# Value products of two key-tile groups per head, and the order of x, residual and power around them, in an attention and FP4 feed-forward kernel

## The chip, the core and the metric

The kernel runs on one core of a Trainium2 chip. The metric is the time of one execution on the device in microseconds (us), the median of several runs. TensorE (PE) multiplies matrices, VectorE (DVE), ScalarE (ACT) and GpSimd (POOL) work element by element, SyncE (SP) issues the transfers. Each engine runs its own instructions in order and waits for the others by semaphores.

## What is computed

For 8 batches of 1024 rows of width 128 the reference computes a pre-normalised latent attention with 8 heads and then a feed-forward block whose operands are rounded to FP4 in blocks of 16:

```python
c_q = h_t @ W_DQ + b_DQ
c_kv = h_t @ W_DKV + b_DKV
...
scores = jnp.einsum('bhsd,bhtd->bhst', q, k) * scale
attn = jax.nn.softmax(scores, axis=-1)
o = jnp.einsum('bhst,bhtd->bhsd', attn, v_c)
...
return o @ W_O + b_O
```

```python
gate = fp4_linear(x, w_gate)
y = fp4_linear(x, w_up)
h = jax.nn.silu(gate) * y
return fp4_linear(h, w_down)
```

The result is `x + attention(layernorm(x))`, and on top of it the feed-forward block of its layernorm.

## The kernel before, in words

The program is written out by hand, engine by engine, with `wait_ge` on semaphores; no scheduler moves anything. The outer loop runs over the 8 batches, the next over the 8 heads of a batch. A head has 8 steps `d` = 0 to 7, one for each tile of 128 keys, and each step handles two halves `u = 2d` and `2d + 1` of 512 queries.

In each step PE first does two score matmuls (`score`, L1274), one for each half, into two PSUM banks in turn. A score into a bank waits until ACT's exponential (`exponentials`, L676) of two halves earlier has read that bank. Then come two probe matmuls (`probe`, L1257) for a head some 1.5 heads ahead; they find the row maxima that the softmax subtracts. The first, from `kk_diff`, goes to ACT (`above_half`, L626), the second, from `kk`, together with ACT's result to DVE (`probe_max`, L867). So ACT does three operations of 128x512 in each step, in the order even exponential, `above`, odd exponential, and DVE one `probe_max`, which PE's second probe of the next step waits for.

What else PE does stands behind the probes of one of the eight steps:

- The probabilities times the values. Queries 0 to 639 go through f16 high and low parts (`split_values`, L1288 and L1290: ten matmuls of 65 columns for each key tile; the low parts come from POOL, L568 and L570). Queries 640 to 1023 go through f32 matmuls whose stationary side has 64 columns (`whole_values`, L1302). An f32 matmul is two passes on PE. Even key tiles write PSUM rows 0 to 63, odd ones rows 64 to 127. The tables `F_TILES`, `P_TILES` and `P_TILES_NEXT` say in which step which key tiles are done; the last tiles of a head are done in the next head's first steps. In the last of those, DVE moves the f32 sums (`move_context`, L894), PE turns them (`turn_values`, L1308) and DVE normalises (`normalize_whole`).
- The feed-forward block of earlier row tiles, in stages one head apart: `turn_context` (L1314) and `attention_out` (L1321), DVE's `residual` and `statistics2`, the standard deviation's power on POOL (`inverse_std2`, L551), `normalize_x2`, the FP4 rounding on DVE (class `Quantizer`, L312 to L349; `store_quantized` writes the tile `wide_q` and frees the semaphore `quantized`), `turn_xq` (L1327; ACT copies its result, L648), `gate_product` and `up_product` (L1331, L1334), `turn_hq` (L1339), `down_out` (L1345), and DVE's `add_out` (L962).
- The projections of the next batch (`project_keys`, `project_cq`, `project_values`, `project_kk`); `kk_slot` gives the steps 0 and 2 of heads 0, 1, 2, 5, 6 and 7 their `project_kk`.

`prob` is a ring of six key tiles: ACT's exponential of a key tile waits until both value products of the tile six before are done (`split_used`, `whole_used`).

## Time and profile before

| what | us |
|---|---|
| median of 3 runs | 1435.72 (1435.37 to 1436.45) |
| the profiled execution, its own time | 1433.31 |
| span in its profile | 1431.5 |
| PE busy | 1315.4 (92%) |
| DVE busy | 1081.5 (76%) |
| ACT busy | 1021.0 (71%) |
| POOL busy | 931.3 (65%) |

The profile shows one execution, and its span is 1.8 us shorter than that execution's time. A PE row lasts until its result is written, so the rows of successive matmuls overlap: what a matmul occupies is read from the start of one row to the start of the next. An f32 matmul has two records.

### The profile page before, as it was taken

Reading aid. Unit: us, or ns where it says so; the run is one execution under the profiler, and the core shown is the slowest. Engines: PE = TensorE matmul, PEld = TensorE weight load, DVE = VectorE, ACT = ScalarE, POOL = GpSimd, SP = SyncE. Lnnn points to the kernel's source line nnn. Section 1 sums busy time; section 2 is a strip of 40 time slices with the busy share of each in tenths; the row PEclk is TensorE's granted clock in tenths of the full one; section 3 lists DMA queues with packets and bytes.
Section 4 is the critical chain, followed back from the end, with each engine's and each line's share of the span. In section 5 each row is a group of like instructions: output and inputs, shape, how many; then the busy total and the mean of one; then the engine's idle time right before and its main releaser. Section 6 shows DMA issues by size and latency. Waiting matters only on the chain.

```text
span 1431.5 us, 32151 instructions
## 1 busy us (share of the span) xinstructions
PE 1315.4 (92%) x10401; PEld 857.4 (60%) x10401; DVE 1081.5 (76%) x2981; ACT 1021.0 (71%) x2147; POOL 931.3 (65%) x1695
## 2 busy tenths in 40 slices
PE   6589999999999999999999999999999999999645
PEld 4255665666666665666666665666656666666333
DVE  3266676887887888887887878887888878887665
ACT  3268777887778777887778777887778777777211
POOL 3057677776776777767676777766777677778210
PEclk8669999999999999999999999999999999999886
DMA  2211011102110111102110111102110111000000
GB/s 76 68 36 31 8 54 42 28 22 59 49 34 22 47 42 39 40 7 60 49 36 22 46 41 39 39 6 60 48 36 9 45 47 41 17 10 9 11 15 10
DMA packets 58654, 50.08 MB, mean 35 GB/s; under 512 B 15621, under 2 KB 43078, under 8 KB 58488
## 3 DMA queue, kind: packets, MB, share of 16 engines
q1 hardware_dynamic: 58488, 48.03, 11.9%
q8 instruction: 84, 1.38, 0.4%
q14 instruction: 82, 0.67, 0.2%
HBM read 10.04 MB, written 4.19 MB: 10 GB/s over the span
## 4 chain that ended last, share of the span: by engine, by line
PE 80%; DVE 7%; ACT 5%; issue 4%; POOL 2%; SPq 1%; DMA 0%; ACTq 0%; DVEq 0%; POOLq 0%
PE scores_ps L1274 18%; PE rowmax_ps L1257 15%; PE values_ps L1302 12%; PE values_ps L1288 5%; PE values_ps L1290 5%; PE miscA L1345 3%; PE miscA L1331 3%; PE values_ps L1308 2%; PE miscB L1334 2%; PE miscB L1321 2%; DVE pair_max L867 1%; ACT prob L676 1%; POOL prob_lo L568 1%; PE miscB L1339 1%; ACT xq_t L648 1%
## 5 line engine op out<-in xcount | busy, mean ns | idle before, releaser
L568 POOL TENSOR_TENSOR prob_lo<-prob 128x256 f16<-128x256 f32 x1024 | 624.1, 630 | 389.5 <-ACT above L626 384.4
L676 ACT ACTIVATE prob<-scores_ps 128x512 f32<-128x512 f32 x1024 | 610.7, 600 | 234.0 <-PE scores_ps L1274 231.0
L867 DVE CUSTOM_DVE_ANT_0 pair_max<-rowmax_ps,above 128x512 f32<-128x512 f32 x512 | 352.5, 689 | 177.5 <-ACT above L626 159.3
L1274 PE MATMUL scores_ps<-cq,kk 100*128 100x512 f32 x1024 | 396.6, 463 | 17.7 <-ACT prob L676 11.7
L626 ACT ACTIVATE above<-rowmax_ps 128x512 f32<-128x512 f32 x512 | 303.3, 592 | 20.9 <-PE rowmax_ps L1257 19.9
L1274 PEld LDWEIGHTS scores_ps<-cq,kk 100*128 100x128 f32 x1024 | 172.9, 191 | 144.2 <-ACT prob L676 67.4
L570 POOL TENSOR_TENSOR prob_lo<-prob 128x128 f16<-128x128 f32 x512 | 236.5, 462 | 4.5 <-ACT prob L676 4.5
L1257 PE MATMUL rowmax_ps<-kk,cq 98*128 98x512 f32 x512 | 211.3, 413 | 14.3 <-DVE row_max L867 14.2
L1302 PE MATMUL values_ps<-prob,c_full 128*64 128x384 f32 x1024 | 222.8, 514 | 0.0
L1257 PE MATMUL rowmax_ps<-kk_diff,cq 98*128 98x512 f32 x512 | 207.9, 406 | 8.5 <-DMA kk_diff<-stage_hi 8.2
L1288 PEld LDWEIGHTS values_ps<-cval,prob 128*128 128x128 bf16 x2560 | 169.0, 100 | 29.0 <-issue 19.3
L1288 PE MATMUL values_ps<-cval,prob 128*128 128x65 f16 x2560 | 182.7, 194 | 1.0 <-POOL prob_lo L570 0.7
L1290 PE MATMUL values_ps<-cval,prob_lo 128*128 128x65 f16 x2560 | 181.4, 193 | 0.0
L1290 PEld LDWEIGHTS values_ps<-cval,prob_lo 128*128 128x128 f16 x2560 | 163.5, 98 | 4.8 <-issue 4.6
L1257 PEld LDWEIGHTS rowmax_ps<-kk,cq 98*128 98x128 f32 x512 | 99.2, 194 | 55.6 <-DVE row_max L867 33.5
L1257 PEld LDWEIGHTS rowmax_ps<-kk_diff,cq 98*128 98x128 f32 x512 | 98.9, 193 | 27.2 <-issue 9.0
L1302 PEld LDWEIGHTS values_ps<-prob,c_full 128*64 128x64 f32 x1024 | 50.8, 135 | 77.7 <-issue 41.2
L551 POOL TENSOR_TENSOR rstd<-var_eps,minus_half 128x1 f32<-128x1 f32 x64 | 38.3, 599 | 47.6 <-DVE var_eps L925 47.6
L349 DVE TENSOR_TENSOR wide_q<-quant 128x480 f32<-128x480 f32 (+2 forms) x66 | 62.7, 951 | 0.4
L1345 PEld LDWEIGHTS miscA<-wdown_t,hq_t 128*128 128x128 f32 x324 | 40.2, 190 | 32.3 <-issue 32.3
L1308 PEld LDWEIGHTS values_ps<-both_halves,ctx_t 128*128 128x128 f32 x384 | 53.0, 192 | 7.3 <-DVE ctx_t L894 2.0
L1345 PE MATMUL miscA<-wdown_t,hq_t 128*128 128x128 f32 x324 | 50.5, 292 | 0.0
(207 smaller groups left out, 1772.9 us busy)
## 6 DMA issues: line engine op xcount, KB each, us to landing
kk<-stage_hi SPq DMA_DIRECT2D x128, 66.0 KB
kk<-stage_hi SPq DMA_DIRECT2D x128, 64.0 KB
kk<-stage_lo SPq DMA_DIRECT2D x128, 64.0 KB
kk_diff<-stage_hi SPq DMA_DIRECT2D x64, 66.0 KB
x_in<-in_L_attn_h_t_dram SPq DMA_DIRECT2D x8, 512.0 KB, 4.3
x_res<-in_L_attn_h_t_dram SPq DMA_DIRECT2D x64, 64.0 KB, 1.9
out_dram<-y SPq DMA_DIRECT2D x64, 64.0 KB
cq<-cq SPq DMA_DIRECT2D x8, 392.0 KB
```

What stands on the lines that cost most here:

```text
L568: pool.tensor_tensor(prob_lo[:, r, part], prob[:, r, part], prob_hi[:, r, part], ALU.subtract)
L570: pool.tensor_tensor(prob_lo[:, r, HALF:HALF + SPLIT], prob[:, NRING + r, 0:SPLIT], prob_hi[:, NRING + r, 0:SPLIT], ALU.subtract).then_inc ...
L626: nc.scalar.activation(above[:, j % 2, :], rowmax_ps[0][:, :], ACT.Relu).then_inc(above_ready, 1)
L676: nc.scalar.activation(prob[:, u % 2 * NRING + tile % NRING, :], scores_ps[u % 2][:, :], ACT.Exp).then_inc(prob_ready, 1)
L867: nc.vector.tensor_tensor_reduce(out=pair_max[:, :], in0=rowmax_ps[1][:, :], in1=above[:, j % 2, :], scale=1.0, scalar=LOWEST, op0=ALU.add ...
L1257: mm(rowmax_ps[second][:, :], cq[par][0][0:QK, j * P:(j + 1) * P], kk[h][0:QK, cols(1)] if second else kk_diff[h][:, :], start=True, stop= ...
L1274: mm(to[:, :], kk[h][:, t * P:(t + 1) * P], cq[par][h % 2][:, cols(half)], start=True, stop=True)\
L1288: mm(to, prob_hi[:, slot, at * P:(at + 1) * P], cval[par][:, t, 0:CW], start=(t == 0 and s == 0), stop=False, skip_group_check=True)
L1290: last = mm(to, prob_lo[:, r, s * P:(s + 1) * P], cval[par][:, t, 0:CW], start=False, stop=(t == NT - 1), skip_group_check=True)
L1302: mm(values_ps[1][k * FW:(k + 1) * FW, 0:HALF - SPLIT], c_full[par][:, t, :], prob[:, r, SPLIT:], start=(t < 2), stop=(t >= NT - 2)).then_ ...
L1308: last = mm(values_ps[1][:, k * FW:k * FW + W], ctx_t[:, k * P:(k + 1) * P], both_halves[:, :], start=True, stop=True)
L1345: last = mm(dst[:, 0:D], hq_t[0:m, t * P:(t + 1) * P], wdown_t[0:m, t, :], start=(t == 0), stop=(t == NIK - 1))
```

## The change

It does six things.

1. `whole_values` has two groups of four key tiles for each head: key tiles 0 to 3 in step 5, tiles 4 to 7 in step 2 of the next head. Before, there were four groups of two (steps 5 and 7, and steps 0 and 2 of the next head).
2. `split_values` of tiles 2 to 4, which stood in step 6, is divided: tiles 2 and 3 in step 6, tile 4 in step 7.
3. In step 1 `turn_xq` stands ahead of the 30 f16 matmuls of tiles 5 to 7, not behind them. The wait for ACT's copy of it at the end of step 1 is left only where step 1 writes the same bank again.
4. In step 2 `attention_out` stands behind the f32 matmuls for all heads; DVE's `residual` and `statistics2` move behind `move_context`.
5. POOL's power stands ahead of the low parts of key tile 4, not behind them.
6. On DVE the rounding's addition stands ahead of `add_out`, and the values' bias addition is parted from the making of their halves, which moves from head 5 to head 6 (`split_halves`).

```diff
-    F_TILES = {4: (0, 2), 6: (2, 5)}
-    P_TILES = {5: (0, 2), 7: (2, 4)}
-    P_TILES_NEXT = {0: (4, 6), 2: (6, 8)}
+    F_TILES = {4: (0, 2), 6: (2, 4), 7: (4, 5)}
+    P_TILES = {5: (0, 4)}
+    P_TILES_NEXT = {2: (4, 8)}
@@ POOL, batch
+                        if u == 8 and in_stage(b, h, 1):
+                            inverse_std2(n - NT)
                         pool.wait_ge(prob_ready, NSTEP * n + u + 1)
...
-                        if u == 8 and in_stage(b, h, 1):
-                            inverse_std2(n - NT)
@@ DVE, split_values of the next batch, in two
-                chain_c.link(nc.vector.tensor_tensor(full, cp, bias_c[:, :].unsqueeze(1).to_broadcast([P, NT, DC]),
-                                                     ALU.add))
+                nc.vector.tensor_tensor(full, cp, bias_c[:, :].unsqueeze(1).to_broadcast([P, NT, DC]),
+                                        ALU.add).then_inc(c_moved, 1)
+
+            def split_halves(b, par):
+
+                chain_c.begin(dve, b)
+                dve.wait_ge(c_moved, b + 1)
+                full = c_full[par][:, :, 0:DC]
@@ DVE, batch
+                    if h == 6 and not last:
+                        split_halves(b + 1, nxt)
...
-                    if s1:
-                        residual(*tile_of(b, h, 1), STEADY[1])
-                        statistics2(h, i)
                     if low[1]:
                         kk_low(*low[1])
...
                     if before:
                         move_context(n - 1)
                     if s1:
+                        residual(*tile_of(b, h, 1), STEADY[1])
+                        statistics2(h, i)
                         chain_v.wait()
...
                     reduce_probe(7)
+                    if s1:
+                        q.add()
                     if s3:
                         add_out(*tile_of(b, h, 3), STEADY[6])
                     if s1:
-                        q.add()
                         q.subtract()
@@ PE, batch
                                 if h == 6:
+                                    pe.wait_ge(c_moved, b + 2)
+                                if h == 7:
                                     pe.wait_ge(c_ready, b + 2)
...
                         if d == 1:
-                            if behind:
-                                split_values(*behind, F_NEXT, NT, before)
                             if in_stage(b, h, 4):
                                 pe.wait_ge(y_ready, i - 2)
                             if s2:
                                 turn_xq(i - 1, STEADY[2])
+                            if behind:
+                                split_values(*behind, F_NEXT, NT, before)
                         if d == 2:
                             if s1 and h == 0:
                                 turn_context(b - 1, h, nxt, STEADY[0])
-                            if s1 and h > 0:
-                                for k in range(2):
-                                    attention_out(i, STEADY[1], k)
...
-                            if s2:
+                            if s2 and (slots[1] or not last and h in (3, 4)):
                                 pe.wait_ge(xq_t_ready, i)
...
-                        if d == 2 and s1 and h == 0:
+                        if d == 2 and s1:
                             for k in range(2):
                                 attention_out(i, STEADY[1], k)
```

PE, head 2 of a middle batch before, from behind the 30 f16 matmuls of step 1 to step 2's end. L1327 is `turn_xq`, L1314 `turn_context`, L1274 the scores, L1257 the probes, L1321 `attention_out`, L1302 `whole_values`:

```order
L1327 MATMUL miscA<-ident,wide_q 128x128 [waits quantized,y_ready]
L1314 MATMUL miscB<-ident,context 128x128 [waits values_used0,kk_hi_ready]
L1314 MATMUL miscB<-ident,context 128x128
L1274 MATMUL scores_ps<-cq_0,kk 128x512 [waits prob_ready,xq_t_ready]
L1274 MATMUL scores_ps<-cq_0,kk 128x512 [waits prob_ready]
L1257 MATMUL rowmax_ps<-kk_diff,cq_0 128x512 [waits above_ready]
L1257 MATMUL rowmax_ps<-kk,cq_0 128x512 [waits probe_reduced]
L1321 MATMUL miscB<-wvo,context_t 128x128 [waits ctx_t_ready]
L1321 MATMUL miscB<-wvo,context_t 128x128
L1302 MATMUL values_ps<-prob,c_full 64x384 [waits prob_ready]
L1302 MATMUL values_ps<-prob,c_full 64x384
```

The same head after the change, from step 0's projection to the start of the f16 matmuls in step 1 (lines are nine higher in the changed file: L1336 is `turn_xq`, L1283 the scores, L1266 the probes):

```order
L1247 MATMUL miscB<-key_diff,absorb 66x512 [waits diff_ready,xn_t_ready]
L1283 MATMUL scores_ps<-cq_0,kk 128x512 [waits prob_ready] x2
L1266 MATMUL rowmax_ps<-kk_diff,cq_0 128x512 [waits above_ready]
L1266 MATMUL rowmax_ps<-kk,cq_0 128x512 [waits probe_reduced]
L1336 MATMUL miscA<-ident,wide_q 128x128 [waits quantized,y_ready]
L1297 MATMUL values_ps<-cval,prob 128x65 [waits prob_lo_ready]
L1299 MATMUL values_ps<-cval,prob_lo 128x65
```

Step 0 holds no value product any more, and the wait for `quantized` now stands ahead of the f16 matmuls. The rest of step 1 and step 2 of that head (L1311 is `whole_values`, L1330 `attention_out`):

```order
L1323 MATMUL miscB<-ident,context 128x128 [waits values_used0,kk_hi_ready]
L1323 MATMUL miscB<-ident,context 128x128
L1283 MATMUL scores_ps<-cq_0,kk 128x512 [waits prob_ready] x2
L1266 MATMUL rowmax_ps<-kk_diff,cq_0 128x512 [waits above_ready]
L1266 MATMUL rowmax_ps<-kk,cq_0 128x512 [waits probe_reduced]
L1311 MATMUL values_ps<-prob,c_full 64x384 [waits prob_ready]
L1311 MATMUL values_ps<-prob,c_full 64x384 x3
L1330 MATMUL miscB<-wvo,context_t 128x128 [waits ctx_t_ready]
L1330 MATMUL miscB<-wvo,context_t 128x128
```

The score at step 1's end no longer waits for `xq_t_ready`, and four f32 tiles stand together ahead of `attention_out`.

DVE, from step 7's `probe_max` (L867) to the next head's first rounding result, before (L962 is `add_out`, L340 and L345 the rounding's addition and subtraction, L349 `store_quantized`):

```order
L867 ISA pair_max,row_max<-rowmax_ps,above 128x512
L867 ISA row_max 128x1
L962 TENSOR_TENSOR y<-miscA,x 128x128
L340 SCALAR_TENSOR_TENSOR quant<-quant 128x480
L345 TENSOR_TENSOR quant<-quant 128x480
L867 ISA pair_max,row_max<-rowmax_ps,above 128x512
L867 ISA row_max 128x1
L349 TENSOR_TENSOR wide_q<-quant 128x480
```

and after the change (L873 is `probe_max`, L341, L346 and L350 the rounding, L968 `add_out`):

```order
L873 ISA pair_max,row_max<-rowmax_ps,above 128x512
L873 ISA row_max 128x1
L341 SCALAR_TENSOR_TENSOR quant<-quant 128x480
L968 TENSOR_TENSOR y<-miscA,x 128x128
L346 TENSOR_TENSOR quant<-quant 128x480
L873 ISA pair_max,row_max<-rowmax_ps,above 128x512
L873 ISA row_max 128x1
L350 TENSOR_TENSOR wide_q<-quant 128x480
```

The addition and `add_out` have changed places; `store_quantized` still stands behind step 0's `probe_max`.

## Rows read from the trace of the kernel before

**Rows 1.** The page: busy time by engine, and the chain's shares by engine.
```profile
PE 1315.4 (92%) x10401; PEld 857.4 (60%) x10401; DVE 1081.5 (76%) x2981; ACT 1021.0 (71%) x2147; POOL 931.3 (65%) x1695
...
PE 80%; DVE 7%; ACT 5%; issue 4%; POOL 2%; SPq 1%; DMA 0%; ACTq 0%; DVEq 0%; POOLq 0%
```

**Rows 2.** Timeline of PE, batch 3, head 6, steps 0 and 1: start us, us, instruction, [idle].
```profile
665.84 0.40 PE L1257 MATMUL rowmax_ps<-kk_diff,cq 98*128 98x512 f32 x1
...
667.99 0.40 PE L1257 MATMUL rowmax_ps<-kk_diff,cq 98*128 98x512 f32 x1
...
669.39 0.31 PE L1327 MATMUL miscA<-ident,wide_q 128*128 128x128 f32 x1
669.53 0.38 PE L1314 MATMUL miscB<-ident,context 128*128 128x128 f32 x2
...
670.63 0.40 PE L1257 MATMUL rowmax_ps<-kk_diff,cq 98*128 98x512 f32 x1
```

**Rows 3.** Timeline of PE, the same head, step 2 to the start of step 5.
```profile
671.63 0.87 PE L1302 MATMUL values_ps<-prob,c_full 128*64 128x384 f32 x4
...
673.00 0.40 PE L1257 MATMUL rowmax_ps<-kk_diff,cq 98*128 98x512 f32 x1
...
673.47 0.76 PE L1331 MATMUL miscA<-wgu_t,xq_t 128*128 128x352 f32 x2
674.07 0.75 PE L1334 MATMUL miscB<-wgu_t,xq_t 128*128 128x352 f32 x2
...
677.33 0.39 PE L1257 MATMUL rowmax_ps<-kk_diff,cq 98*128 98x512 f32 x1
```

**Rows 4.** Timeline of PE, the same head, steps 6 and 7, and head 7's first probe.
```profile
679.58 0.40 PE L1257 MATMUL rowmax_ps<-kk_diff,cq 98*128 98x512 f32 x1
...
681.71 0.39 PE L1257 MATMUL rowmax_ps<-kk_diff,cq 98*128 98x512 f32 x1
...
683.16 0.93 PE L1345 MATMUL miscA<-wdown_t,hq_t 128*128 128x128 f32 x6
683.85 0.71 PE L1274 MATMUL scores_ps<-cq,kk 100*128 100x512 f32 x2
684.40 0.39 PE L1257 MATMUL rowmax_ps<-kk_diff,cq 98*128 98x512 f32 x1
```

**Rows 5.** Timeline of PE, batch 0, head 2, step 3, which holds nothing else.
```profile
122.56 0.40 PE L1257 MATMUL rowmax_ps<-kk_diff,cq 98*128 98x512 f32 x1
...
124.15 0.50 PE L1274 MATMUL scores_ps<-cq,kk 100*128 100x512 f32 x1 [0.48 <-ACT prob L676]
124.49 0.39 PE L1257 MATMUL rowmax_ps<-kk_diff,cq 98*128 98x512 f32 x1
```

**Rows 6.** Timeline of DVE, batch 3, head 7, steps 0 and 1.
```profile
685.60 0.68 DVE L867 CUSTOM_DVE_ANT_0 pair_max<-rowmax_ps,above 128x512 f32<-128x512 f32 x1
...
686.21 1.08 DVE L349 TENSOR_TENSOR wide_q<-quant 128x480 f32<-128x480 f32 x1
```

**Rows 7.** Timeline of PE, batch 3, head 5, the starts of steps 0, 2 and 3, and the gate.
```profile
644.90 0.40 PE L1257 MATMUL rowmax_ps<-kk_diff,cq 98*128 98x512 f32 x1
...
650.35 0.39 PE L1257 MATMUL rowmax_ps<-kk_diff,cq 98*128 98x512 f32 x1
...
652.77 0.40 PE L1257 MATMUL rowmax_ps<-kk_diff,cq 98*128 98x512 f32 x1
...
653.42 0.86 PE L1331 MATMUL miscA<-wgu_t,xq_t 128*128 128x352 f32 x2
```

**Rows 8.** Timeline of PE, batch 3, head 3, step 2 and the second score behind it.
```profile
609.52 0.40 PE L1257 MATMUL rowmax_ps<-kk_diff,cq 98*128 98x512 f32 x1
...
612.52 0.50 PE L1274 MATMUL scores_ps<-cq,kk 100*128 100x512 f32 x1 [0.71 <-ACT prob L676]
```

**Rows 9.** Waits of PE, whole span: who, for whom, us in total, times, longest.
```profile
PE rowmax_ps L1257 <- DVE row_max L867: 14.2, 22, 1.6
```

**Rows 10.** Waits of DVE, whole span, the same columns.
```profile
DVE wide L929 <- POOL rstd L551: 32.1, 53, 1.3
```

More of the change, by code:

```diff
@@ L255, in mla_fp4_ffn_kernel @@
         c_projected, c_ready = sem("c_projected"), sem("c_ready")
-        chain_ln, chain_c = Chain(sem("chain_ln"), 4), Chain(sem("chain_c"), 2)
+        chain_ln, chain_c = Chain(sem("chain_ln"), 4), Chain(sem("chain_c"), 1)
+        c_moved = sem("c_moved")
         kk_projected, kk_hi_ready = sem("kk_projected"), sem("kk_hi_ready")
@@ L838, in split_values @@
             def split_values(b, par, src):
-                chain_c.begin(dve, b)
                 dve.wait_ge(c_projected, b + 1)
@@ L1139, in _ @@
             split_values(0, 0, scores_ps[0])
+            split_halves(0, 0)
             kk_low(0, 3)
@@ L1536, in _ @@
             all_batches(batch)
-            whole_values(B - 1, H - 1, *P_TILES_NEXT[0], 1)
             split_values(B - 1, H - 1, F_NEXT, NT, 1)
```

## The prediction

> **What bounds the kernel now.** The page first: PE is busy 92% of the span and holds 80% of the chain [rows 1], so PE's order is what counts, and every other engine only where PE waits for it. The page's average does not tell where that is, so I went to PE's timeline, step by step. A step is taken from the start of one kk_diff probe to the next. In head 6 of batch 3 steps 0 and 1 take 670.63 - 665.84 = 4.79 us [rows 2], step 2 2.37, steps 3 and 4 4.33 [rows 2, 3], step 5 2.25, step 6 2.13 and step 7 2.69 [rows 3, 4]. The reader is to see that the starts follow without idle, apart from three things.
>
> First, a step has a floor. Step 3 of an early head holds only two scores and two probes, four matmuls of some 0.23 us, yet takes 124.49 - 122.56 = 1.93 us, and its second score waits 0.48 for an exponential [rows 5]. The loop is: probe, ACT's `above`, ACT's odd exponential, next odd score, next probe. A step with less than 1.93 us of PE work gains nothing by being made lighter. Second, step 1 of head 6 ends with a wait: its last transposes start at 669.53 and step 2 at 670.63, 1.10 later [rows 2], where two transposes, two scores and no wait would take 0.17 + 0.55. Third, PE waits for DVE's maxima, 22 times, 14.2 us in all [rows 9]; these lie mostly in heads 0 and 7.
>
> **The change, part by part (head 6).** *Two pairs of f32 tiles become one four.* Two passes of 352 columns take 674.07 - 673.47 = 0.60 us, so two of 384 take 0.65. A pair has four passes in a row of 0.87 us [rows 3], less than four times 0.325, so two tiles run side by side and a pair streams for 0.65. What the pair costs: step 0 is 2.15 long [rows 2] and holds five other matmuls of 0.23, so 0.99 is left, 0.34 over the streaming, for getting into the 64-column form and out of it. A group of four then costs 0.99 + 0.65 = 1.64, and each merger spares 0.34 of PE's work; the bounds are 0.65 (the second pair only streams) and 0.99 (it pays entry again), and I take 0.65, since the row's own second passes follow without a new entry.
>
> The Trainium skill, TensorEngine Tiling (Array Packing), section Tiling Modes, says that changing the tiling mode, unlike changing the tile, drains TensorE. By that rule alone the change would give 0.34 twice a head, which is the first rival below; the 0.34 agrees with a drain, but the rule does not see what the emptied steps wait for.
>
> *Steps 2 and 5* each hold one pair more: 2.37 + 0.65 = 3.02 and 2.25 + 0.65 = 2.90. In step 2 `attention_out` only changes places with the f32 tiles. The odd exponential of step 2 now waits for tile 4's product, some 0.5 later than before; behind it stand the other half of the group and `attention_out`, and the score that needs it comes later still, so I cost that at nothing (0.1 if the cover fails).
>
> *Step 7* loses its pair and gets ten f16 matmuls. Thirty take 669.39 - 667.99 less two probes, 0.93 [rows 2], so ten take 0.31. `down_out` takes 0.69 behind a pair, 0.10 of it its exposed weight load [rows 4]: two probes 0.47, `down_out` and its end 0.67, f16 0.31, and 0.55 from the first score to the next probe [rows 4] make 2.00, against 2.69 (some 0.1 of that was a wait for DVE).
>
> *Step 6* loses ten f16 matmuls, but in head 6 it sits at the chain turn_max, ACT's copies, two exponentials, which moves with step 5: it stays at 2.13 [rows 4]. Bounds 1.83 and 2.13.
>
> *Steps 0 and 1.* Emptied, step 0 has 1.16 of PE work and falls on the floor of 1.93, not lower. That is not even what decides. `turn_xq` now stands ahead of the f16 matmuls and needs `quantized`, and DVE writes that behind step 0's `probe_max`, whose input comes from ACT. In the row DVE's `store_quantized` ends at 686.21 + 1.08, that is 2.89 after step 0's start at 684.40 [rows 4, 6]. This distance is set by step 0 itself, so it stays. PE would be at `turn_xq` 1.93 + 0.47 = 2.40 after that start, and so waits about half a microsecond with 30 f16 matmuls, the scores and the probes queued behind it. Steps 0 and 1 then take 2.89 + 0.06 to be told + 0.18 for the turn with its weight load + 0.93 f16 + 0.17 two transposes + 0.55 = 4.78 against 4.79. What the merger and the wait for ACT's copy give is spent on the wait for DVE. DVE's own work from step 7's `probe_max` (addition, `add_out`, subtraction) ends about 3.2 after step 7's start, and step 0's `probe_max` could start 2.00 + 1.2 after it [rows 4, 6]: it just fits, with no slack.
>
> Sum for head 6: 4.78 + 3.02 + 4.33 + 2.90 + 2.13 + 2.00 = 19.16 against 18.56, **+0.60**.
>
> *The other heads of a batch*, against eight times 0.60 = 4.80. Heads 1, 5 and 7 have two projections more: steps 0 and 1 took 650.35 - 644.90 = 5.45 [rows 7] and become 4.78 + 0.46 = 5.24, -0.6 for the three. In heads 1, 4, 5 and 7 the gate of step 3 starts 0.65 behind the probe, 0.47 in head 6 [rows 7, 3], because DVE's low part stands behind `residual`; with `residual` moved that wait goes, with its exposed load 0.28 each, -1.1. In heads 1 to 5 step 6 holds a projection or transposes and lies over its floor, so ten f16 matmuls less give 0.30 each, while step 7 has no DVE wait to lose: -1.0 together. Head 3's step 2 waits for ACT until its second score at 3.00 us [rows 8], which covers the second pair: -0.65. Head 0: no transposes in step 1 and a covered wait in step 2, -0.5. The waits for DVE in heads 0 and 7, about 1.4 a batch [rows 9], go: step 5 is longer, and POOL's power comes earlier, which removes DVE's wait for it, 53 times, 32.1 us [rows 10]; PE feels only the part in rows 9, so the power is not costed twice: -1.4. In heads 3 and 4 DVE comes to step 7 late, after the projections' low parts, and the slack is used up: +0.5. Sum: 4.80 - 0.6 - 1.1 - 1.0 - 0.65 - 0.5 - 1.4 + 0.5 = **about 0.05 for a batch**, 0.3 for six.
>
> *The first batch* has no feed-forward work, and steps 0, 3 and 7 are on the floor either way: the pairs added to steps 2 and 5 count where those steps don't wait already, at most 1.3 a head, and step 0 gives back at most 0.5 where it has projections; I take +2.4. *The last batch* has no projections behind head 2, so heads 3 to 6 have step 0 on the floor before too: +0.83 each; heads 0 to 2 +0.8 together, the end without probes -0.8: +3.3.
>
> Total: 0.3 + 2.4 + 3.3 = **+6**. The profiled execution took 1433.3, its span 1431.5; 1439.3 for it, and as the median of the runs is 2.4 higher, **1441.7**. A measurement of this kernel can tell about 0.2%, 2.9 us, from no change.
>
> **The rivals.**
>
> *Faster, by the drains.* If neither floor nor `quantized` held PE, the mergers would give 0.68 in each of 63 heads, 43 us, 1393. For it: PE is 92% busy. Against: rows 5 and 6, both measured distances. Chance 0.06.
>
> *Somewhat faster.* The wait for `quantized` is shorter than worked out, by 0.2 in the 55 heads that have it, because the addition ahead of `add_out` lets DVE begin step 0 sooner: -11, 1431. Against: step 0's `probe_max` waits for ACT then, not for DVE. Chance 0.19.
>
> *Slower, DVE has no slack.* Each tenth by which DVE comes later to step 0's `probe_max` is added to `turn_xq`, and nothing behind it gives it back. At 0.3 in 55 heads 16 us more than the forecast, 1458. For it: the fit has no margin, and step 7 shrinks by 0.69. It decides from 0.1 on. Chance 0.18.
>
> *The four tiles don't join*, each pair pays entry: 0.34 twice in 63 heads on top, 1485. Against: the second passes in rows 3. Chance 0.03.
>
> **How the numbers follow.** The forecast has 0.54, and by its unknowns (0.05 in each of four steps, 55 heads) reaches from 1433 to 1451. Taking in most of the second and third rival, the range is 1428 to 1457. Faster by over 0.2%: 0.06 + 0.16 + 0.03 = 0.25; within: 0.03 + 0.14 = 0.17; slower: 0.58.
>
> **What would show it.** Right: step 0 at 1.9 us with its second score waiting for ACT; PE idle ahead of `turn_xq`, about half a microsecond, released by DVE's L350; steps 2 and 5 0.65 longer, step 7 2.0; no DVE wait for POOL's power. Wrong: `turn_xq` without a wait, or step 0 near 1.2, would break the middle part; a group of four that takes 2.0 the first.

## The result and the profile after

The changed kernel takes 1481.95 us (median of 6 runs, 1479.84 to 1491.82) against 1436.09 for the kernel before beside it: 1.0324 times as long, 95% interval 1.0293 to 1.0356. The forecast was 1441.7 with a range of 1428 to 1457, so the sign was right and the size was not.

The page of the changed kernel, busy time by engine and the chain's shares by engine, answers to [rows 1]:

```profile
PE 1316.6 (89%) x10401; PEld 887.5 (60%) x10401; DVE 1091.3 (74%) x2981; ACT 1020.1 (69%) x2147; POOL 946.6 (64%) x1695
...
PE 59%; DVE 23%; issue 8%; ACT 7%; SPq 1%; POOL 1%; DMA 1%; ACTq 0%; DVEq 0%; POOLq 0%
```

PE does as much as before in a longer span. DVE holds 23% of the chain, 7% before: work that PE had covered has come onto the path. Waits of PE, whole span, changed kernel (who, for whom, us in total, times, longest), and one of DVE's below:

```profile
PE scores_ps L1283 <- ACT prob L677: 40.6, 108, 0.7
PE miscA L1336 <- DVE wide_q L350: 27.8, 53, 0.5
...
PE rowmax_ps L1266 <- DVE row_max L873: 9.7, 22, 0.9
...
DVE wide L935 <- POOL rstd L552: 0.7, 1, 0.7
```

The first row was 11.7 us in 21 waits before: the emptied step 0 now ends with a wait for an exponential. The second row is new: `turn_xq` waits for DVE's `store_quantized` in 53 heads, 0.52 each. The last is what is left of the 32.1 us of [rows 10].

Taken step by step as in the prediction (from one kk_diff probe to the next, summed over eight heads, mean of batches 1 to 6; e1, e7 and e11 are experiments below), us for each batch:

| step | 0 | 1 | 2 | 3 | 4 | 5 | 6 | 7 | batch |
|---|---|---|---|---|---|---|---|---|---|
| before | 17.50 | 23.93 | 20.73 | 18.05 | 17.89 | 18.24 | 21.91 | 21.63 | 159.88 |
| changed | 15.43 | 30.06 | 25.60 | 16.86 | 17.91 | 23.27 | 18.96 | 17.36 | 165.44 |
| e1 | 15.45 | 24.79 | 26.08 | 16.86 | 17.91 | 23.28 | 18.95 | 17.62 | 160.93 |
| e7 | 15.44 | 21.62 | 26.07 | 16.88 | 17.90 | 23.28 | 19.20 | 17.22 | 157.61 |
| e11 | 17.55 | 24.68 | 20.83 | 18.05 | 17.89 | 23.28 | 19.21 | 17.46 | 158.96 |

The loss is in step 1, +6.13 a batch. Steps 0 and 1 together grew by 4.06, where -0.6 was forecast. Steps 2 and 5 grew and steps 3, 6 and 7 shrank, and head 0 has 1.14 of step 2's 4.87. Timeline of PE, changed kernel, batch 3, head 2, from step 7 of head 1 to the start of step 3 (start us, us, instruction, [idle before]); it answers to [rows 2]:

```profile
596.29 0.39 PE L1266 MATMUL rowmax_ps<-kk_diff,cq 98*128 98x512 f32 x1
...
598.25 0.40 PE L1266 MATMUL rowmax_ps<-kk_diff,cq 98*128 98x512 f32 x1
...
599.85 0.50 PE L1283 MATMUL scores_ps<-cq,kk 100*128 100x512 f32 x1 [0.48 <-ACT prob L677]
600.19 0.40 PE L1266 MATMUL rowmax_ps<-kk_diff,cq 98*128 98x512 f32 x1
600.63 0.50 PE L1266 MATMUL rowmax_ps<-kk,cq 98*128 98x512 f32 x1
601.68 0.30 PE L1336 MATMUL miscA<-ident,wide_q 128*128 128x128 f32 x1 [0.54 <-DVE wide_q L350]
...
603.43 0.39 PE L1266 MATMUL rowmax_ps<-kk_diff,cq 98*128 98x512 f32 x1
603.66 0.39 PE L1266 MATMUL rowmax_ps<-kk,cq 98*128 98x512 f32 x1
603.98 1.51 PE L1311 MATMUL values_ps<-prob,c_full 128*64 128x384 f32 x8
...
606.43 0.40 PE L1266 MATMUL rowmax_ps<-kk_diff,cq 98*128 98x512 f32 x1
```

The first line is the start of head 1's step 7, the second that of step 0. Step 0 is 1.94 and ends with the wait for ACT, and step 2 is 3.00 with four tiles in one row: both as forecast. But step 1's second probe comes 0.44 behind the first in place of 0.23, and `turn_xq` 3.43 after step 0's start, where 2.95 was forecast: the wait is as long as forecast and begins later. Step 1 lasts 3.24, not 2.85. DVE and POOL beside it:

```profile
597.50 0.69 DVE L873 CUSTOM_DVE_ANT_0 pair_max<-rowmax_ps,above 128x512 f32<-128x512 f32 x1
...
598.12 1.08 DVE L341 SCALAR_TENSOR_TENSOR quant<-quant 128x480 f32<-128x480 f32 x1
599.12 0.28 DVE L968 TENSOR_TENSOR y<-miscA,x 128x128 f32<-128x128 f32 x1
599.32 0.65 DVE L346 TENSOR_TENSOR quant<-quant 128x480 f32<-128x480 f32 x1
599.90 0.68 DVE L873 CUSTOM_DVE_ANT_0 pair_max<-rowmax_ps,above 128x512 f32<-128x512 f32 x1
...
600.50 1.03 DVE L350 TENSOR_TENSOR wide_q<-quant 128x480 f32<-128x480 f32 x1
...
597.50 1.18 POOL L571 TENSOR_TENSOR prob_lo<-prob 128x256 f16<-128x256 f32 x2 [0.24 <-ACT above L627]
598.64 0.81 POOL L573 TENSOR_TENSOR prob_lo<-prob 128x128 f16<-128x128 f32 x1
599.45 1.56 POOL L571 TENSOR_TENSOR prob_lo<-prob 128x256 f16<-128x256 f32 x2
```

and the same stretch of the kernel before, batch 3, head 6's step 7:

```profile
684.13 0.29 DVE L962 TENSOR_TENSOR y<-miscA,x 128x128 f32<-128x128 f32 x1 [0.55 <-PE miscA L1345]
684.34 0.65 DVE L340 SCALAR_TENSOR_TENSOR quant<-quant 128x480 f32<-128x480 f32 x1
685.02 0.66 DVE L345 TENSOR_TENSOR quant<-quant 128x480 f32<-128x480 f32 x1
...
682.87 1.19 POOL L568 TENSOR_TENSOR prob_lo<-prob 128x256 f16<-128x256 f32 x2
684.02 0.40 POOL L570 TENSOR_TENSOR prob_lo<-prob 128x128 f16<-128x128 f32 x1
685.59 1.19 POOL L568 TENSOR_TENSOR prob_lo<-prob 128x256 f16<-128x256 f32 x2 [1.17 <-ACT above L626]
```

Before, DVE had waited 0.55 for `down_out` and its addition began when POOL's low part was nearly done; the addition took 0.65. After, step 7 is 0.6 to 0.7 shorter in most heads, and the addition begins 0.62 after the start of POOL's low part, not 1.47 after it, and takes 1.08. So `probe_max` of step 0 begins 599.90 - 598.25 = 1.65 after the step, 1.20 before [rows 4, 6]. Over batches 1 to 6 the medians are 0.71 and 1.08 for the addition, and 1.27 and 1.61 for `probe_max`.

Some heads lose more. In head 6 of the same batch PE stands 0.55 ahead of `turn_xq` until 684.75, and the next stretches of the windows view (bounds, busy us of PE, weight loads, DVE, ACT and POOL, granted clock, DMA), against head 2's in the last row, read:

```profile
685.40:686.50 1.10, 1.10 (x24) 1.10 (x22) 0.00 (x0) 0.00 (x0) 1.10 (x4) 0.50 0.25 76
686.50:687.40 0.90, 0.90 (x7) 0.81 (x5) 0.63 (x3) 0.18 (x1) 0.27 (x1) 0.50 0.24 75
601.70:602.70 1.00, 1.00 (x31) 0.99 (x32) 0.44 (x2) 0.28 (x2) 1.00 (x3) 1.00 0.26 78
```

A granted clock of 0.50 is the lower of TensorE's two levels, 1.2 of 2.4 GHz. 24 matmuls are counted in 1.1 us there, 31 in 1.0 at full clock. Step 1 of this head is 4.54 long; in batches 2 and 4 to 6, at full clock, 3.22 to 3.24. In batches 1 to 7 the clock falls in step 1 of ten heads; before, in none. Nine of the ten falls begin behind this wait; one (batch 1, head 2) begins ahead of it and is there in e1 too.

### The profile page after: what moved, and what is told of

Same layout as the page of the kernel before. It is cut to its first block, busy times and chain, and to the rows that moved or that the text cites. A ratio compares the mean times of both kernels' runs of the same rounds, so it can differ in the third digit from the quotient of the medians.

```text
span 1479.9 us, 32141 instructions
## 1 busy us (share of the span) xinstructions
PE 1316.6 (89%) x10401; PEld 887.5 (60%) x10401; DVE 1091.3 (74%) x2981; ACT 1020.1 (69%) x2147; POOL 946.6 (64%) x1695
## 4 chain that ended last, share of the span: by engine, by line
PE 59%; DVE 23%; issue 8%; ACT 7%; SPq 1%; POOL 1%; DMA 1%; ACTq 0%; DVEq 0%; POOLq 0%
PE scores_ps L1283 11%; PE values_ps L1311 11%; PE rowmax_ps L1266 10%; DVE pair_max L873 6%; DVE quant L341 4%; DVE wide_q L350 4%; PE values_ps L1297 4%; PE values_ps L1299 4%; ACT above L627 3%; PE values_ps L1317 2%; PE miscB L1330 2%; PE miscA L1340 2%; PE miscB L1343 2%; ACT prob L677 2%; DVE quant L331 2%
## 5 line engine op out<-in xcount | busy, mean ns | idle before, releaser
L571 POOL TENSOR_TENSOR prob_lo<-prob 128x256 f16<-128x256 f32 x1024 | 628.7, 634 | 418.0 <-ACT above L627 410.8
L873 DVE CUSTOM_DVE_ANT_0 pair_max<-rowmax_ps,above 128x512 f32<-128x512 f32 x512 | 352.1, 688 | 222.0 <-ACT above L627 203.8
L1283 PE MATMUL scores_ps<-cq,kk 100*128 100x512 f32 x1024 | 414.5, 468 | 43.2 <-ACT prob L677 40.6
L1283 PEld LDWEIGHTS scores_ps<-cq,kk 100*128 100x128 f32 x1024 | 179.6, 194 | 130.6 <-ACT prob L677 92.1
L573 POOL TENSOR_TENSOR prob_lo<-prob 128x128 f16<-128x128 f32 x512 | 252.7, 494 | 7.2 <-ACT prob L677 7.2
L1266 PE MATMUL rowmax_ps<-kk,cq 98*128 98x512 f32 x512 | 215.7, 421 | 11.0 <-DVE row_max L873 9.7
L1266 PE MATMUL rowmax_ps<-kk_diff,cq 98*128 98x512 f32 x512 | 209.5, 409 | 8.5 <-DMA kk_diff<-stage_hi 8.2
L1297 PE MATMUL values_ps<-cval,prob 128*128 128x65 f16 x2560 | 196.3, 196 | 2.7 <-POOL prob_lo L573 2.4
L1299 PE MATMUL values_ps<-cval,prob_lo 128*128 128x65 f16 x2560 | 195.4, 196 | 0.0
L1311 PE MATMUL values_ps<-prob,c_full 128*64 128x384 f32 x1024 | 194.2, 501 | 0.0
L1297 PEld LDWEIGHTS values_ps<-cval,prob 128*128 128x128 bf16 x2560 | 182.5, 102 | 19.6 <-issue 9.5
L1299 PEld LDWEIGHTS values_ps<-cval,prob_lo 128*128 128x128 f16 x2560 | 171.1, 99 | 6.1 <-issue 4.6
L1266 PEld LDWEIGHTS rowmax_ps<-kk,cq 98*128 98x128 f32 x512 | 100.1, 195 | 66.0 <-DVE row_max L873 45.5
L1311 PEld LDWEIGHTS values_ps<-prob,c_full 128*64 128x64 f32 x1024 | 62.5, 137 | 91.1 <-issue 74.7
L1266 PEld LDWEIGHTS rowmax_ps<-kk_diff,cq 98*128 98x128 f32 x512 | 99.8, 195 | 24.7 <-issue 9.0
L341 DVE SCALAR_TENSOR_TENSOR quant<-quant 128x480 f32<-128x480 f32 (+3 forms) x73 | 66.4, 909 | 0.3
L350 DVE TENSOR_TENSOR wide_q<-quant 128x480 f32<-128x480 f32 (+2 forms) x66 | 62.1, 942 | 0.4
L891 DVE TENSOR_REDUCE ctx_sum<-values_ps 128x160 f32<-128x320 f32 x64 | 31.4, 491 | 37.3 <-PE values_ps L1299 37.3
```

What stands on the lines that cost most here:

```text
L341: self.chain.mark(nc.vector.scalar_tensor_tensor(out=self.a, in0=self.a, scalar=TIES_DOWN, in1=self.b, op0=ALU.mult, op1=ALU.add))
L350: return nc.vector.tensor_tensor(self.dst, self.blocks(self.a), self.spread(self.scale), ALU.mult)
L571: pool.tensor_tensor(prob_lo[:, r, part], prob[:, r, part], prob_hi[:, r, part], ALU.subtract)
L573: pool.tensor_tensor(prob_lo[:, r, HALF:HALF + SPLIT], prob[:, NRING + r, 0:SPLIT], prob_hi[:, NRING + r, 0:SPLIT], ALU.subtract).then_inc ...
L873: nc.vector.tensor_tensor_reduce(out=pair_max[:, :], in0=rowmax_ps[1][:, :], in1=above[:, j % 2, :], scale=1.0, scalar=LOWEST, op0=ALU.add ...
L1266: mm(rowmax_ps[second][:, :], cq[par][0][0:QK, j * P:(j + 1) * P], kk[h][0:QK, cols(1)] if second else kk_diff[h][:, :], start=True, stop= ...
```

## The experiments

"Before" beside the experiments took 1438 to 1442 us, so ratios are compared.

**e1: `turn_xq` behind the f16 matmuls again.**
```diff
-                            if s2:
-                                turn_xq(i - 1, STEADY[2])
                             if behind:
                                 split_values(*behind, F_NEXT, NT, before)
+                            if s2:
+                                turn_xq(i - 1, STEADY[2])
```


> The changed kernel with turn_xq behind the 30 f16 matmuls again, all other parts kept. Theory (the loss is PE standing ahead of turn_xq, with everything of step 1 queued behind it): PE reaches turn_xq 1.93 + 0.47 + 0.93 = 3.33 us after step 0's start, later than the 3.24 at which DVE's store_quantized ends, so the wait of 27.8 us in 53 times is gone and with it the ten stretches in which the granted clock fell to half behind that wait. Step 1 of head 2 falls from 3.23 to about 2.3, of heads 1, 5 and 7 from 3.67 to about 3.1, of heads 3 and 4 from 4.1 to about 3.5: 5.7 us a batch and about 15 us for the clock, 1426 us (1418 to 1434). Rival (the groups of four, or DVE's late arrival at the probe maxima, hold the time whatever stands ahead): step 1 stays over 3 us in head 2, 1455 to 1475.

Measured 1451.3, ratio 1.0084 (1.0051 to 1.0117). The wait and the nine falls of the clock are gone and 2.4% of the 3.2% with them. But 1426 was too low: step 1's second probe still waits for DVE (0.42 behind the first in head 2), so that head's step 1 is 2.51, not 2.3, and head 0 gains nothing in steps 1 and 2 together, 6.97 in batch 3 against 6.98 in the changed kernel.

**e2: PE kept at work during the wait.**
```diff
                             if s2:
+                                for _ in range(5):
+                                    tr(STEADY[2][:, 0:P], ident[:, :], ident[:, :])
                                 turn_xq(i - 1, STEADY[2])
```


> The changed kernel with five transposes of the identity into turn_xq's bank (overwritten by turn_xq at once) ahead of turn_xq, some 0.09 us each, so that PE works through most of its wait of 0.54 us instead of standing. Nothing becomes available earlier. Theory (part of the loss, some 15 us, is the granted clock, which falls to half for 3.41 us behind that idle time in ten heads): the ten stretches disappear, every step keeps its length where the clock was full, and the time is about 1467 us (1462 to 1473). Rival (the falls have another origin, or only mark disturbed places): the time stays within 3 us of the changed kernel's, or grows by up to 5 us if the five take longer than the wait.

Measured 1469.78, ratio 1.0204 (1.0175 to 1.0232). Of the ten falls only the one of batch 1, head 2 is left, and head 2's step 1 in batch 3 nearly keeps its length, 3.17. Nothing was available earlier. The difference is 1.0324 - 1.0204 = 1.2%, about 17 us, and not all of it is the clock: heads that ran at full clock in both got 0.07 shorter too, for a reason that stays open. The low clock itself cost the nine heads 1.3 to 1.6 each in steps 1 and 2, against the same heads or like ones at full clock, about 14 us in all.

**e3: the tables alone on the kernel before.**
```diff
-    F_TILES = {4: (0, 2), 6: (2, 5)}
-    P_TILES = {5: (0, 2), 7: (2, 4)}
-    P_TILES_NEXT = {0: (4, 6), 2: (6, 8)}
+    F_TILES = {4: (0, 2), 6: (2, 4), 7: (4, 5)}
+    P_TILES = {5: (0, 4)}
+    P_TILES_NEXT = {2: (4, 8)}
...
-            whole_values(B - 1, H - 1, *P_TILES_NEXT[0], 1)
```


> The kernel before with the new tables alone: two groups of four f32 tiles for each head and key tile 4 in step 7; all orders on PE, DVE and POOL as before. Theory (the tables cost little by themselves: step 0 falls to its floor of 1.93, steps 2 and 5 grow by 0.65, step 7 shrinks by 0.7 and step 6 by 0.3 in heads 1 to 5; PE reaches turn_xq at 3.33 us, after DVE's late 3.24): between 0 and +1 us a batch, with first and last batch 1444 us (1437 to 1450), no idle time ahead of turn_xq. Rival (the tables alone carry the loss, by DVE or by the f32 groups): 1465 or more. Second rival (the mergers spare 0.34 twice a head and nothing waits): 1400 to 1420.

Measured 1460.53, ratio 1.0149 (1.0117 to 1.0181), between the theory and its first rival. Step 0 gives 2.06 a batch and step 1 takes 2.16 back: step 0's `probe_max` begins 1.60 (median) after the step here too, and the wait for ACT's copy at the end of step 1 is left, 2.92 for head 2's step 1 against 2.51 in e1. Head 0's step 2 grows by 1.19. Step 3 of heads 1, 4, 5 and 7 loses 0.27 to 0.31 although `residual` is not moved.

**e4: part 3 alone on the kernel before** (the `turn_xq` lines of the change, and its wait for ACT's copy).

> The kernel before with part 3 alone: turn_xq ahead of the 30 f16 matmuls, and the wait for ACT's copy at the end of step 1 only where the bank is written again; pairs of f32 tiles as before. Theory (turn_xq ahead costs the distance from PE's arrival to the end of store_quantized, 2.91 us after step 0's start; step 0 is 2.15 to 2.40 long in six heads, so the wait is 0.1 to 0.35 there and 0.5 in heads 3 and 4; the wait for ACT's copy that goes is worth 0.4): no change in heads 2 and 6, -0.2 in 1, 5 and 7, +0.2 in 3 and 4, and perhaps some falls of the clock in heads 3 and 4: 1436 us (1431 to 1445). Rival (turning ahead costs 0.4 or more in each head whatever the tables are): 1455 or more.

Measured 1441.97, ratio 1.0016 (0.9996 to 1.0036): no change, with the signs by head as expected: steps 0 and 1 together +0.22 and +0.30 in heads 3 and 4, -0.16 to -0.20 in 1, 5 and 7, +0.07 and -0.02 in 2 and 6. So `turn_xq` ahead costs nothing on balance while step 0 holds a pair; where the step is on its floor even with the pair, in heads 3 and 4, it costs 0.2 to 0.3.

**e5: DVE's rounding one step earlier, in the changed kernel.**
```diff
                         normalize_x2(h, i)
+                        largest(i, q)
...
-                        largest(i, q)
                         q.scales()
                         q.invert()
                         q.divide()
+                        q.exponents()
...
+                    add_first = last or h not in (3, 4, 5)
...
-                        q.exponents()
                         q.steps()
+                        if add_first:
+                            q.add()
...
-                    if s1:
+                    if s1 and not add_first:
                         q.add()
```


> The changed kernel with DVE's rounding started one step earlier, nothing left out: the block maxima in step 4, the exponents in step 5, the addition in step 6 (in heads 3 to 5 of all batches but the last it stays in step 7), so that step 7 holds add_out and the subtraction alone. Theory (DVE is late, because step 7 shrank from 2.69 to 1.99 us with the same DVE work in it: step 0's probe_max begins 1.60 us after the step's start where it began 1.20 to 1.27 before, and store_quantized and turn_xq follow it): probe_max begins at 1.2 to 1.3 in most heads, store_quantized ends at 2.9 in place of 3.24, the wait ahead of turn_xq falls from 0.52 to about 0.2 and the clock's falls behind it disappear: 0.33 in some 45 heads and 15 us, 1450 us (1442 to 1458). Rival (probe_max of step 0 waits for ACT's loop, as the forecast had it, so DVE's earlier end changes nothing): 1478 to 1486, store_quantized still at 3.24.

Measured 1470.2, ratio 1.0228 (1.0201 to 1.0255), half of what was expected. `probe_max` does begin at 1.20 and `store_quantized` ends at 2.90 (medians), and head 2's step 1 falls to 2.86, the forecast's 2.85. The wait stays at 25.2 us, since PE now comes earlier too: that is the half microsecond of the forecast. Heads 4, 5 and 6, which follow those whose addition stayed in step 7, gain nothing against their steps at full clock, and the clock still falls in head 4 of six batches.

**e6, e7 and e8: the rounding of e5 on e1 (e6), the same with key tile 5 in step 0 (e7), and that rounding on the kernel before (e8).** e7 differs from e6 by
```diff
                             if slots[0]:
                                 project_kk(*slots[0], slots[0][0] % 2)
+                            if behind:
+                                split_values(*behind, F_NEXT, F_NEXT + 1, before)
...
-                                split_values(*behind, F_NEXT, NT, before)
+                                split_values(*behind, F_NEXT + 1, NT, before)
```


> The kernel with turn_xq behind the f16 matmuls (e1) and the same earlier rounding. Theory: in e1 the second probe of step 1 came 0.42 behind the first and not 0.23, and the f16 matmuls 0.34 behind that, since it waited for step 0's probe_max; with DVE early step 1 loses 0.2 to 0.3 in most heads, and step 7 of head 3 its 0.5: 12 to 16 us under e1's 1451, 1437 us (1431 to 1443). Rival (DVE's lateness costs nothing once turn_xq stands behind the f16 matmuls): 1448 to 1454.

> e6 with the ten f16 matmuls of key tile 5 moved from step 1 to step 0, behind its projection. Step 0 has 1.16 us of PE work in a floor of 1.93 (1.62 in heads 1, 5 and 7), so 0.31 fits into it. Theory (the group of four empties a step that cannot become shorter; filled again, the mergers pay): step 0 stays at 1.93, step 1 is 0.25 to 0.31 shorter in 50 to 56 heads, 15 us under e6, about 1422 us (1414 to 1430), below the kernel before. Rival (step 1 then waits for store_quantized or ACT instead): within 4 us of e6.

> The control: the kernel before with the earlier rounding alone, pairs and orders as before. Theory (before, step 7 is 2.6 long and DVE is not late, so starting it earlier has little to give; it may cost where POOL's power, which the kernel before has behind the low parts, holds the normalisation and now the block maxima of step 4): 1432 to 1442 us, about no change. Rival (earlier rounding is a gain by itself, whatever the groups): 1425 or less, and the gain of e6 and e7 would have to be put down to it.

e6: 1442.33, ratio 1.0024 (1.0004 to 1.0044). e7: 1424.4, ratio 0.9914 (0.9891 to 0.9937), faster than the kernel before. e8: 1459.53, ratio 1.0152 (1.0123 to 1.018). By itself the earlier rounding is a loss: steps 6 and 7 grow by 2.16 and 0.88 a batch, and PE's waits for DVE's maxima go from the 14.2 us of [rows 9] to 23.3. So what e6 and e7 gain is not the rounding's own. In e8 POOL's power still stands behind the low parts, and DVE waits 32.2 us for it; the kernel before with both the power and the rounding earlier was not run, so their joint share in e7 is open. Head 2's steps 0 and 1 in e7:

```profile
578.58 0.39 PE L1269 MATMUL rowmax_ps<-kk_diff,cq 98*128 98x512 f32 x1
...
579.27 0.20 PE L1300 MATMUL values_ps<-cval,prob 128*128 128x65 f16 x1
...
580.52 0.40 PE L1269 MATMUL rowmax_ps<-kk_diff,cq 98*128 98x512 f32 x1
580.75 0.40 PE L1269 MATMUL rowmax_ps<-kk,cq 98*128 98x512 f32 x1
...
581.60 0.30 PE L1339 MATMUL miscA<-ident,wide_q 128*128 128x128 f32 x1
...
582.43 0.39 PE L1269 MATMUL rowmax_ps<-kk_diff,cq 98*128 98x512 f32 x1
```

Step 0 holds ten f16 matmuls and is still 1.94, the second probe is 0.23 behind the first, `turn_xq` waits for nothing, and step 1 is 1.91.

**e9: the group of four split, on e7.** In step 2 `attention_out` stands between the two pairs.
```diff
-                        if d in P_TILES_NEXT and behind:
-                            whole_values(*behind, *P_TILES_NEXT[d], before)
+                        if d == 2 and behind:
+                            whole_values(*behind, 4, 6, before)
+                        if d == 2 and s1:
+                            for k in range(2):
+                                attention_out(i, STEADY[1], k)
+                        if d == 2 and behind:
+                            whole_values(*behind, 6, 8, before)
...
-                        if d == 2 and s1:
-                            for k in range(2):
-                                attention_out(i, STEADY[1], k)
```


> e7 with attention_out's two matmuls between the two pairs of step 2's group, so that the 64-column form is left and entered once more in that step; the work is the same. Theory (a pair costs 0.34 us of entry and exit beside its 0.65 of streaming, and four tiles in a row pay that once): step 2 grows by about 0.34 in the 55 heads that have attention_out, 3.35 in place of 3.01 in heads 1, 2 and 4 to 7, 18 us over e7, 1442 us (1434 to 1450). Rival (the pass into the form is hidden behind the matmuls beside it, and the 0.34 is something else of step 0): step 2 within 0.05 of 3.01, 1422 to 1427.

Measured 1449.92, ratio 1.0076 (1.0052 to 1.0099). Step 2 is 0.35 longer in heads 1, 2 and 4 to 7; head 0 adds 2.2 a batch of its own, as `attention_out` waits for ACT's copy between the pairs there. This is the direct price of one merger in that version. Step 2 of head 2:

```profile
595.42 0.40 PE L1269 MATMUL rowmax_ps<-kk_diff,cq 98*128 98x512 f32 x1
595.65 0.40 PE L1269 MATMUL rowmax_ps<-kk,cq 98*128 98x512 f32 x1
595.98 0.87 PE L1314 MATMUL values_ps<-prob,c_full 128*64 128x384 f32 x4
596.78 0.71 PE L1333 MATMUL miscB<-wvo,context_t 128*128 128x128 f32 x4
597.42 0.87 PE L1314 MATMUL values_ps<-prob,c_full 128*64 128x384 f32 x4
...
598.80 0.40 PE L1269 MATMUL rowmax_ps<-kk_diff,cq 98*128 98x512 f32 x1
```

**e10: head 0 repaired, on e7.**
```diff
-                        if u == (3 if h else 5) and in_stage(b, h, 1):
+                        if u == (3 if h else 4) and in_stage(b, h, 1):
                             copy_context_t(i, STEADY[0])
...
-                    if h == 0 and not last:
-                        row_statistics(b + 1, 0)
                     reduce_probe(1)
                     if before:
                         normalize_split(*before)
+                    if h == 0 and not last:
+                        row_statistics(b + 1, 0)
```


> e7 with two places of head 0 changed: ACT copies the turned context ahead of step 2's odd exponential, not behind it, and DVE's four row statistics stand behind normalize_split. Theory (in head 0 the odd exponential waits for tile 4's product, which the group of four brings later, the copy stands behind it, and attention_out waits for the copy 0.38 us; turn_context waits 0.47 for DVE): step 2 of head 0 loses 0.4 to 0.9 in batches 1 to 7, 3 to 6 us, 1420 us (1415 to 1425). Rival (another wait takes the place, the exponential's own): step 2 of head 0 stays within 0.2, 1422 to 1427.

Measured 1417.85, ratio 0.9845 (0.9812 to 0.9877): step 2 of head 0 loses 0.79 in batches 1 to 6. This version beats both kernels.

**e11: one merger alone, on the kernel before** (`F_TILES` and `P_TILES` of the change, `P_TILES_NEXT` as before).

> The kernel before with one merger alone: tiles 0 to 3 as a group of four in step 5, tile 4's f16 matmuls in step 7; the pairs of steps 0 and 2 stay, and so do all orders. Theory (a merger pays where the step that it empties has other work, and step 0 with its pair is 2.15 to 2.40 long, so PE comes to step 1's second probe and to turn_xq after DVE): step 5 +0.64, step 7 -0.6 to -0.8, step 6 -0.3 in heads 1 to 5, steps 0 to 4 unchanged: about -2 us a batch, 1424 us (1416 to 1431). Rival (DVE's lateness from the shorter step 7 reaches step 0 and 1 all the same): steps 0 and 1 together 0.2 or more longer, 1436 to 1446.

Measured 1432.2, ratio 0.9961 (0.9944 to 0.9979): a gain, half of what was expected. In heads 1, 2 and 5 to 7 steps 0 and 1 stay within 0.07 (step 0 is 2.15 to 2.40 there), in heads 3 and 4, where step 0 is 1.93, they grow by 0.25 and 0.36. The merger pays, and DVE's lateness is felt where step 0 is on its floor.

**e12 and e13: what makes DVE late.** e12 leaves out most of the low halves of the probabilities from the second batch on, on the changed kernel; e13 undoes the exchange of two operations of DVE there.
```diff
+                        narrow = not (isinstance(b, int) and b == 0)
...
-                            part = slice(k * HALF // 2, (k + 1) * HALF // 2)
+                            part = slice(k * HALF // 2, k * HALF // 2 + (16 if narrow else HALF // 2))
...
+                        tail = 16 if narrow else SPLIT
...
```
```diff
-                    if s1:
-                        q.add()
                     if s3:
                         add_out(*tile_of(b, h, 3), STEADY[6])
                     if s1:
+                        q.add()
                         q.subtract()
```


> The changed kernel with POOL's low parts cut to 16 columns per operation from the second batch on: most low halves of the probabilities are left out, POOL is free nearly all the time, and DVE's instructions and their order stay. Theory (DVE's additions and stores that begin while one of POOL's low parts is at work end 0.51 us after it; this and not their own length of 0.65 makes DVE late): L341 takes 0.65 in place of 1.08 and L350 0.7 in place of 1.03, step 0's probe_max begins at 1.2 to 1.3 after the step's start and store_quantized ends near 2.5, the wait ahead of turn_xq falls from 0.52 to 0.15 or less, the clock does not fall behind it: 1435 us (1420 to 1450). Rival (an instruction that stands directly behind probe_max is 0.4 longer by its place): L341 and L350 keep 1.0 to 1.1 and the time stays at 1474 to 1486.

> The changed kernel with the one exchange on DVE undone: add_out ahead of the addition again. Theory (the addition meets POOL's low part in either order, as in e3, where it took 0.88 and the subtraction 0.74): step 0's probe_max still begins 1.55 to 1.6 after the step's start, the wait stays at about 0.5, 1476 to 1486 us. Rival (the exchange made DVE late): L340 and L345 at 0.65, probe_max at 1.25, 1455 to 1468.

e13: 1485.8, ratio 1.0312 (1.0264 to 1.036), as the changed kernel; `probe_max` begins at 1.60. e12: 1414.25, ratio 0.9819 (0.9788 to 0.9849). DVE in e12, head 2 of batch 3, whose step 0 starts at 582.32:

```profile
582.15 0.66 DVE L341 SCALAR_TENSOR_TENSOR quant<-quant 128x480 f32<-128x480 f32 x1
...
583.51 0.69 DVE L875 CUSTOM_DVE_ANT_0 pair_max<-rowmax_ps,above 128x512 f32<-128x512 f32 x1
...
584.13 0.65 DVE L350 TENSOR_TENSOR wide_q<-quant 128x480 f32<-128x480 f32 x1
```

Order and place are the changed kernel's, POOL is free, the addition takes 0.66, `probe_max` begins at 1.19, and one wait of 0.2 us is left of 53. So DVE is late because the shortened step brings its work beside POOL's, and not by the exchange. The time itself, below the range expected, can't be set against the kernel before, which was not run with POOL relieved; head 0 alone is 2.3 a batch shorter in it than in the changed kernel.

## Why the prediction was right in its sign and wrong in its size

- **Where the loss lies**: of its 6 us the forecast put 0.3 into batches 1 to 6, 2.4 into batch 0 and 3.3 into the last batch. Between the two profiles batches 1 to 6 grew by 33.4, batch 0 by 1.6 and the last batch by 9.9 up to its last probe and 3.2 behind it. So the right sign is partly luck: the forecast's plus came from the ends, and the loss from the middle.
- **The floor of step 0**: right. 1.91 to 1.95 in every head, as means of batches 1 to 6.
- **The group of four**: right. Steps 2 and 5 are 3.01 and 2.90 in head 6 at full clock (3.02 and 2.90 forecast), and e9 measures the entry at 0.35 (0.34). The fourth rival falls; that its 1485 lies near the measured time is chance. That the drains alone would give 43 us, the first rival, is refuted. The Trainium skill, TensorEngine Tiling (Array Packing), section Tiling Modes, says that a change of the mode drains TensorE. The 0.35 agrees with that.
- **Steps 6 and 7**: right, 2.13 and 1.99 in head 6 (2.13 and 2.00).
- **Steps 0 and 1**: this step failed, at the sentence "This distance is set by step 0 itself, so it stays." The end of `store_quantized` moved from 2.89 to about 3.24 after step 0's start. DVE's work was summed with durations of rows in which POOL was nearly done (0.65 for the addition); in the shortened step it meets POOL's low part and takes 1.08 (e12, e13). It was to end 3.2 after step 7's start, and in the rows above it ends 599.32 + 0.65 - 596.29 = 3.68 after it. The reading that `probe_max` waits for ACT was off before as well: its row at 685.60 has no idle time ahead of it [rows 6], nor have 46 of the 48 heads of batches 1 to 6, and it follows DVE's own subtraction. Only with DVE early (e5) does it wait for ACT, and begins at 1.19. The "no slack" that the forecast noted was a deficit of 0.35 to 0.4 that also holds step 1's second probe. That is the third rival, and a little beyond its 0.3.
- **The clock**: missing from the forecast and from all rivals. The wait itself had its right length, 0.52 against "about half a microsecond"; what a stand of that length does to the granted clock was not asked. It cost about 14 us (e2), which the third rival's 1458 lacked as well.
- **Head 0**: -0.5 was forecast for its steps 1 and 2; they took 0.69 + 1.14 more, some of it low clock. "I cost that at nothing (0.1 if the cover fails)" held in heads 1 to 7. In head 0 the copy of the context stands behind the exponential that waits for tile 4's product, and `attention_out` waited 0.38 for it. Repairing that and DVE's order gives 0.79 (e10).
- **Right sizes, wrong or partial reasons**: step 3 of heads 1, 4, 5 and 7 fell by 0.3, but e3 shows the same without moving `residual`, and e11, whose step 2 is as before, does not: the longer step 2 covers DVE's low part. Step 6 of head 0 fell by 1.20, 0.95 of it in e3 with POOL's power where it was.
- **Where the gain went**: with all else equal, 2.4 of the 3.2% went to `turn_xq` ahead of the f16 matmuls (e1), 1.0 of it by way of the clock. Of the 0.8% that is left, 0.6 goes with DVE's earlier rounding (e6). What the mergers took out of step 0 was lost, as that step can't be shorter. Filled again, with DVE relieved, the kernel is faster than the one before: e7 and e10.

## What to carry to other kernels

A duration read beside an idle neighbour is not the duration beside a busy one: before a step is shortened, look at what the other engines do in the place to which its work moves. Ask of each step that is emptied which loop sets its floor, and put other work there before counting the gain. A wait moved ahead of a queue of work is to be priced by the arrival of what it waits for after the change, and by what an idle TensorE does to its clock.

## What the runs showed of the hardware

- DVE's additions and stores of 128x480 that begin during one of POOL's low parts end 0.51 us after it, whatever their start: 0.511 to 0.519 in 76 additions and stores of the kernel before and 93 of the changed one, batches 1 to 6. Only where 0.11 or less of POOL's operation is left do they take their own 0.65, as they do with POOL relieved (e12). POOL's operations are stretched in turn: L571 and L573 of 0.6 and 0.4 us stand at 0.9 to 1.0 and 0.81 where they meet DVE's. The Trainium skill, SBUF — State Buffer, section SBUF: two separate sides, says that the two engines share a pair of ports under a lock which one instruction holds to its end. The constant 0.51 behind POOL's end agrees with it.
- A stand of PE of 0.54 us, among probes and small matmuls, was followed in nine heads by a granted clock of 0.50. In forty others with waits of 0.51 to 0.55 it was not, and why these nine stays open; five small transposes in its place ended these nine falls (e2). In e7, which has no such wait, the clock fell nowhere between 100 us and the last probe.
